# Edge attention of layer 2: target logits turned first, one spread moved to TensorE, the last batches and the norm rearranged

**Profiler page.** How to read it: one execution, slowest core, us unless ns; L and a number is a source line. 1 busy time by engine, 2 the same in 40 slices (tenths; PEclk the granted TensorE clock), 3 DMA queues, 4 the chain that set the end, 5 groups by cost and what they waited for, 6 DMA issues and landing times.

```text
span 935.0 us, 15392 instructions
## 1 busy us (share of the span) xinstructions
PE 859.6 (92%) x5599; PEld 682.9 (73%) x5599; DVE 440.5 (47%) x1408; ACT 282.1 (30%) x629; POOL 184.5 (20%) x185
## 2 busy tenths in 40 slices
PE   5899998899999999899987778999999999899798
PEld 4776656899999877689966667777887655566665
DVE  7988665522222330542367985422435152430623
ACT  4211462122222113233336983322111211115210
POOL 3101000122221200035425872000100300000231
PEclk9999999999999999999997999999999999799999
DMA  8303002288896603249542000343200100302796
GB/s 305 151 2 95 1 0 54 86 323 319 319 331 231 236 1 136 56 144 319 164 152 94 2 2 1 132 165 119 91 1 1 35 0 1 136 29 107 223 346 243
DMA packets 28007, 120.41 MB, mean 129 GB/s; under 512 B 5401, under 2 KB 10032, under 8 KB 20132
## 3 DMA queue, kind: packets, MB, share of 16 engines
q1 hardware_dynamic: 22372, 104.40, 31.4%
q0 software_dynamic: 5280, 14.95, 4.7%
q10 hardware_dynamic: 285, 0.13, 0.1%
HBM read 106.11 MB, written 13.36 MB: 128 GB/s over the span
## 4 chain that ended last, share of the span: by engine, by line
PE 69%; DVE 14%; issue 5%; DMA 5%; ACT 3%; POOL 1%; DVEq 1%; SPq 0%; POOLq 0%; ACTq 0%
PE PS L841 8%; PE PS L487 5%; PE PS L856 5%; PE PS L908 4%; PE PS L499 4%; PE PS L573 4%; PE PS L892 4%; PE PS L1292 3%; PE PS L932 2%; PE PS L983 2%; PE PS L453 2%; PE PS L972 2%; PE PS L648 2%; DMA arena<-flat_rows,route 2%; PE PS L470 2%
## 5 line engine op out<-in xcount | busy, mean ns | idle before, releaser
L453 PE MATMUL PS<-const 128*128 128x128 f32 x630 | 80.9, 283 | 4.8 <-DVE X L1382 2.1
L453 PEld LDWEIGHTS PS<-const 128*128 128x128 f32 x630 | 75.9, 196 | 9.0 <-DVE X L1382 2.9
L841 PE MATMUL PS<-HT,ring 128*128 128x128 f32 x680 | 79.1, 276 | 3.3 <-DVE HT L1536 1.7
L841 PEld LDWEIGHTS PS<-HT,ring 128*128 128x128 f32 x680 | 78.4, 192 | 4.6 <-issue 3.9
L2772 POOL DMA_INDIRECT slot_rows<-ST,route x41 | 41.4, 1010 | 151.3 <-ACT ST L2484 90.3
L2710 POOL TENSOR_TENSOR col<-col,power 125x4 f32<-125x4 f32 (+2 forms) x13 | 11.9, 917 | 299.6 <-DVE col L1375 219.5
L2810 POOL TENSOR_TENSOR arena<-arena,ring 125x625 f32<-125x625 f32 x40 | 55.6, 1420 | 26.5 <-ACT arena L2572 22.7
L1948 DVE TENSOR_TENSOR HT<-HT,PS 128x256 f32<-128x256 f32 (+1 forms) x51 | 19.1, 376 | 88.7 <-ACT HT L2473 70.5
L648 PE MATMUL PS<-HT 125*128 125x126 bf16 x530 | 41.3, 226 | 7.3 <-DVE HT L1761 7.2
L856 PE MATMUL PS<-ring,HT 128*128 128x256 f32 x204 | 46.8, 380 | 0.0
L648 PEld LDWEIGHTS PS<-HT 125*128 125x128 bf16 x530 | 31.3, 101 | 16.9 <-DVE HT L1761 16.1
(11 more groups left out here) (481 smaller groups left out, 1681.9 us busy)
## 6 DMA issues: line engine op xcount, KB each, us to landing
ring<-in_experts SPq DMA_DIRECT2D x17, 1386.0 KB, 6.4
ring<-in_experts SPq DMA_DIRECT2D x17, 768.0 KB, 6.4
ring<-in_experts SPq DMA_DIRECT2D x11, 1026.0 KB, 8.3
arena<-in_experts SPq DMA_DIRECT2D x10, 1024.0 KB, 9.3
ring<-in_experts SPq DMA_DIRECT2D x7, 1024.0 KB, 7.1
arena<-in_experts SPq DMA_DIRECT2D x6, 1026.0 KB, 8.4
arena<-in_gnn SPq DMA_DIRECT2D x5, 1024.0 KB, 5.8
ring<-in_experts SPq DMA_DIRECT2D x8, 513.0 KB, 3.8
```

Source lines behind the costliest of these rows:

```text
L453: pe.matmul(PS[:, bank, at:at + 128], ident, ident, start=True, stop=True)
L841: mm = pe.matmul(PS[:, bank, at:at + SLOTS], both[:, j, k, m * 128:(m + 1) * 128], xs[0][i % 2][:, k, :], start=(k == 0), stop=(k == KD - 1))
```

**Old kernel.**

| what | before |
|---|---|
| median of 3 runs | 937.11 us (936.68 to 937.33) |
| the profiled execution's own time | 936.82 us |
| its span in the trace | 935.0 us |
| TensorE busy | 859.6 us (92%) |
| VectorE busy | 440.5 us (47%) |
| ScalarE busy | 282.1 us (30%) |
| GpSimd busy | 184.5 us (20%) |
| granted clock, mean | 0.98 |

**Task.**

```python
x = x + _L2_gnn_ref(_layernorm(x), L2_gnn_W_u, L2_gnn_b_u, L2_gnn_W_v, src, dst)
x = x + _L2_ffn_ref(_layernorm(x)[None], L2_ffn_router_w, L2_ffn_w1, L2_ffn_b1, L2_ffn_w2, L2_ffn_b2)[0]
```

**Patch.**

1. TensorE's order behind the projection is now: the turn of the logits for VectorE, then the spread of head 0 for `masked`, then the spread of head 0 for `rise`. The spread for `masked` no longer begins on the first half of the logits.
2. The spread of head 1 is a TensorE matmul behind the turn of step 0, no longer a ScalarE copy.
3. VectorE makes `v4` ahead of the first `masked`, and does `count_edges` of the first steps ahead of the masked tiles of head 1 and 2 that stood before them.
4. Batch 3 of the sums is added behind the last `count_edges`; batch 4 uses other PSUM banks, and the statistics and the variance of tiles 0 to 2 are taken between its two parts.
5. The fill matmuls are 6 for 10 at the head of the loop, and 13 for 23 ahead of the next stage's transposes.

```diff
 (TensorE, layer2_gnn)
-                pe.wait_ge(act_free, n["a"] - 1)
-                for c0, c1 in ((0, 375), (375, 512), (512, N)):
-                    if c0 == 375:
-                        pe.wait_ge(act_free, n["a"])
-                    mm = pe.matmul(PF[0:TP, 1024 + c0:1024 + c1], ident[0:NX, 0:1].broadcast_to([NX, TP]), uvT[0:NX, c0:c1],
-                                   start=True, stop=True)
-                mm.then_inc(u_full, 1)
                 bank = dve_bank()
+                pe.wait_ge(act_free, n["a"])
                 for t in range(NT):
                     mm = pe.transpose(PS[0:TP, bank, t * 40:(t + 1) * 40], uvT[:, t * TP:(t + 1) * TP], ident[0:40, 0:40])
                 mm.then_inc(dve_full, 1)
+                def spread(h, at):
+
+                    for c0, c1 in ((0, 512), (512, N)):
+                        mm = pe.matmul(PF[0:TP, at + c0:at + c1], ident[0:NX, h:h + 1].broadcast_to([NX, TP]),
+                                       uvT[0:NX, c0:c1], start=True, stop=True)
+                    mm.then_inc(u_full, 1)
+
+                spread(0, 1024)
+                spread(0, 0)
                 emptied()
-                pe.wait_ge(act_free, n["a"])
-                for c0, c1 in ((0, 512), (512, N)):
-                    mm = pe.matmul(PF[0:TP, c0:c1], ident[0:NX, 0:1].broadcast_to([NX, TP]), uvT[0:NX, c0:c1],
-                                   start=True, stop=True)
-                mm.then_inc(u_full, 1)
                 steps = NX * NT
-                stay_busy(4, 10)
+                stay_busy(4, 6)
...
-                    if b == 4 and part == 0:
-                        pe.wait_ge(gat_y, 4)
+                    if b == 4:
+                        pe.wait_ge(shift_ready, NX + 1)
...
                 for i in range(steps):
+                    if i == 1:
+                        pe.wait_ge(shift_ready, 2)
+                        spread(1, 1024)
                     turn(i)
...
-                transposes(XN, busy=23)
+                transposes(XN, busy=13)
 (VectorE, layer2_gnn)
-                link(masked(0))
                 b = bank()
                 taken(dve.tensor_copy(vcol, PS[0:TP, b, 0:NT * 40].rearrange("p (t e) -> p t e", t=NT)[:, :, 32:40]))
                 own_banks()
                 dve.tensor_scalar(v4, vcol, 4.0, None, ALU.mult).then_inc(rising_ready, 1)
+                masked(0)
                 link(dve.tensor_scalar(v08, vcol, 0.8, None, ALU.mult))
...
-                ahead_of = {0: (5, 6), 1: (7, 8), 2: (9,), 3: (10, 11), 4: (12, 13), 5: (14,)}
+                ahead_of = {1: (5, 6), 2: (7, 8), 3: (9,), 4: (10, 11, 12), 5: (13, 14)}
...
-                    if i >= 13 and i % 8 == 5:
+                    if 13 <= i < 37 and i % 8 == 5:
                         dve.wait_ge(gat_turned, i // 8)
                         add_sums(i // 8 - 1, 0, 8).then_inc(gat_y, 1)
                 count_edges(steps - 1)
+                dve.wait_ge(gat_turned, 4)
+                add_sums(3, 0, 8)
                 dve.wait_ge(gat_turned, 5)
-                add_sums(4, 0, 6)
+                link(add_sums(4, 0, 6))
+                for t in range(3):
+                    ins = dve.bn_stats(stats[:, t, :], X[:, t, :])
+                link(ins)
+                variance(0, 3)
                 dve.wait_ge(gat_turned, 6)
                 ins = add_sums(4, 6, 8)
                 ins.then_inc(gat_taken, 1)
                 dve.wait_ge(gat_taken, 1)
+                for t in range(3, NT):
+                    ins = dve.bn_stats(stats[:, t, :], X[:, t, :])
+                link(ins)
...
-                layer_norm(X, XN, True)
+                layer_norm(X, XN, True, measured=True, split=3)
 (ScalarE, layer2_gnn)
-                    if i == 2:
-                        spread(1)
 (GpSimd)
-            rstd()
+            rstd_parts(3)
```

More of the change, by code:

```diff
@@ L1079, in turn_output @@
                     pe.wait_ge(gat_sums, b + part + 1)
-                    if b == 4 and part == 0:
-                        pe.wait_ge(gat_y, 4)
+                    if b == 4:
+                        pe.wait_ge(shift_ready, NX + 1)
                     for k in pairs:
-                        mm = pe.transpose(PS[0:TP, b % 2 if b < 4 else 1 - part, k * 128:(k + 1) * 128], sums_t[:, b % 2, k * TP:(k + 1) * TP],
+                        mm = pe.transpose(PS[0:TP, b % 2 if b < 4 else 2 + part, k * 128:(k + 1) * 128], sums_t[:, b % 2, k * TP:(k + 1) * TP],
                                           ident)
@@ L1389, in add_and_measure, with layer_norm @@
                 link(ins)
-            def layer_norm(src, dst, signal, measured=False, times=1.0, plus=1e-5):
+            def layer_norm(src, dst, signal, measured=False, times=1.0, plus=1e-5, split=NT - 1):
                 mv = col[:, 64:64 + NT * 2].rearrange("p (t s) -> p t s", t=NT)
                 if measured:
-                    variance(NT - 1, NT, times, plus)
+                    variance(split, NT, times, plus)
                 else:
@@ L1400, in layer_norm @@
                 for t in range(NT):
-                    if t == 0 or measured and t == NT - 1:
+                    if t == 0 or measured and t == split:
                         dve.wait_ge(rstd_ready, n["norm"] - (measured and t == 0))
@@ L2053, in add_sums @@
                 def add_sums(b, j0, j1):
-                    y = PS[0:TP, b % 2 if b < 4 else int(j0 == 0), :].rearrange("p (t c) -> p t c", c=64)
+                    y = PS[0:TP, b % 2 if b < 4 else 2 + int(j0 > 0), :].rearrange("p (t c) -> p t c", c=64)
                     den, rden = gate_flat[:, 80 + j0:80 + j1], gate_flat[:, 120 + j0:120 + j1]
@@ L2710, in rstd, with rstd_parts @@
                 pool.tensor_tensor(col[:, 8 + t0:8 + t1], col[:, t0:t1], power[:, t0:t1], ALU.pow).then_inc(rstd_ready, 1)
-            def rstd_parts():
-                rstd(0, NT - 1)
-                rstd(NT - 1, NT)
+            def rstd_parts(split=NT - 1):
+                rstd(0, split)
+                rstd(split, NT)
             def bias_to_x(bias, normed):
```

**Effect.** Slower: a run takes 0.63% more time than it did.

The changed kernel took 944.97 us (median of 7 runs, 938.56 to 945.61), the kernel before beside it 936.68 us (7 runs, 932.5 to 937.33): ratio 1.0063, 95% interval 1.0041 to 1.0086. It is slower, and outside the range. A second set of runs of both, made with the experiments, gave 941.08 us (12 runs, 938.79 to 946.86) against 937.64 us (29 runs): ratio 1.0031, interval 1.0015 to 1.0046.

What follows compares the result with a forecast made beforehand. It took VectorE, nearly always busy for some 40 us after the loop's head, as what counts there. Head 1.0 us plus end 0.4 us gave 1.4 us gained, 937.1 to 935.7 us, range 932.6 to 938.8.

Steps and rivals of the forecast that it cites:

- the strongest way to a slower time: Before the next stage: 13 fill matmuls leave TensorE idle about 2 us, clock falls, 2 to 4 us more; slower 0.20.
- The head of the loop: Loop head: VectorE begins its steady work earlier, head 1's spread moves to TensorE; 1.0 us gained, within 0.3 to 2.5.
- the first turn: Loop head: logits turned before the spreads, so the first turn comes 0.5 to 1 us earlier.
- The end of the loop and the norm: Loop end: moving batch 3's addition gives 0.4 us; its later place against the split norm hiding GpSimd's power comes out even.
- taking the turns of step 37 at once: Loop end: VectorE takes step 37's transposes without waiting behind batch 3's addition; 0.4 us gained.

Runs made afterwards that it cites:

- the new head alone: Changed kernel's head of the loop, with the end of the stage, the norm and the 23 fill matmuls of the kernel before; 938.09 us, ratio 1.0003.

**Why the prediction was wrong.**

**The main cause.** The changed kernel is slower because it has 13 matmuls for 23 as a fill ahead of the transposes of the next stage. With the 23 put back and all else left as changed, it took 936.68 us against 941.08 us, and 1.0006 (0.9982 to 1.0029) of the kernel before. With 13 put into the kernel before and nothing else, that took 944.43 us against 937.64 us, 1.0065 (1.0044 to 1.0085). Single runs spread by some 10 us, so the size is read from the traces: from the first normalized tile to the first expert's second layer the changed kernel took 14.85 and 14.91 us in two traces, and 10.42 us with the 23 put back. In the trace the fill of 3.07 us ends early, TensorE idles for 1.98 us, the granted clock falls to 0.50, the lower of its two levels (1.2 and 2.4 GHz), and the router's matmuls take 4.49 us for 2.39 and the first expert's 6.80 us for 4.48. All three traces with 13 show this fall, none of the five with 23. The Trainium skill, page "TensorE: Matmul & The Clock Gate", section "HAM oscillation — how this bites in real kernels", describes a wait of TensorE after which the next matmuls start at half the clock. The traces agree in this order of events, with 4.49 us for 2.39, though the transposes right behind the wait still ran at the upper level; the waits that the Trainium skill shows there are of 3 to 5 us, and here the fall came behind 1.98 us and 2.34 us.

**The step that failed: the weight given to the fill.** The prediction saw the gap of about 2 us, named the fall of the clock behind it, and priced it at 2 to 4 us more, ending near 939.3 us. But it kept this as the strongest way to a slower time, with a chance of 0.20 for slower, and left it out of the sum: the shorter fill stood there at nothing. The runs put 4.4 to 4.6 us there in the changed kernel and 5.5 us in the kernel before with the short fill, in three traces of three. The price was also a little low: the router's matmuls lost 2.1 us and the first expert's 2.3 us. That the fall was certain could not be read from the trace of before: of its three gaps of TensorE over 2 us (2.70 us up to 14.38 us, 2.69 us up to 501.97 us, 2.20 us up to 557.34 us) only the second had a fall behind it. Even one in three was a term of about 1 us by the forecast's own price. Why the fall came each time behind the short fill, and in only three of eight traces behind the gap of 2.2 us in the loop, stays open.

**The head of the loop, forecast as 1.0 us gained: not there.** The kernel with the new head alone ran at 1.0003 (0.9985 to 1.0022) of the kernel before. The early start came, and larger than said: the first turn began 2.2 us earlier behind the projection's first matmul in all five traces with the new head than in the trace of before (9.3 us for 11.5), where 0.5 to 1 us were forecast, though the first masked tile came 1.2 us later and not 0.7 us. The edge count of step 0 came after 10.2 to 10.8 us for 14.7 us, and the masked tiles of head 1 after 11.4 to 11.9 us in four traces, for 12.5 to 13.3 us with the old head, but after 13.2 us in the fifth, where head 1's spread met the lower clock.

The failed step is that such a start passes through the 40 steps. Of the 3.9 to 4.5 us at step 0, what was left at step 12 lay between 1.5 us gained and 1.2 us lost, and the edge count of step 36 stood no earlier: 78.3 to 81.4 us behind that matmul in five traces with the new head, 77.7 to 79.9 us in three with the old one. Two things took the lead back, as far as single traces show it. One is the transfer of the logits of heads 3 to 7, for which ScalarE now waited 1.40 to 4.18 us: at the same 10.2 us of the lower clock, step 12 came after 35.9 us with a wait of 1.40 us and after 37.4 us with one of 3.00 us. The other is the clock: with that transfer cut in two nobody waited for it and 1.4 us were left at step 12, but two falls further on, for one before, took them, and the kernel took 939.26 us, no faster than before. From step 12 to step 36 the time was 42.4 to 42.5 us with one fall of the clock, with the old head as with the new, 41.3 us without a fall and 44.0 and 44.1 us with two. Whether the new head also makes the falls more frequent (13.6 to 20.4 us at the lower level up to step 36, against 10.2 to 17.0 us) can't be told from so few traces, and stays open.

**The end of the loop and the norm, forecast as 0.4 us and even: nearly right.** From the edge count of step 36 to the first normalized tile the time went from 12.87 us to 12.22 to 12.24 us in all four traces of changed ends, 0.65 us less: 0.3 us from taking the turns of step 37 at once, as forecast, and 0.35 us from the last additions and the norm, where GpSimd's power is now hidden and the forecast had expected nothing. The normalized rows then came 0.15 us more spread out, so 0.5 us is left. It stands in all four traces and is too small for the medians.

**The rest of the first result was chance.** Of the 8.8 us between the two first spans, 3.96 us had arisen ahead of the stage, in code that did not change: the clock was at 0.91, 0.90 and 0.93 in the first three stretches of 20 us, and at 1.00 before. A second trace of the changed kernel showed one of its four early falls again and not the others, and the second set of runs gave the changed kernel 941.08 us for 944.97 us and put the change at 1.0031 (1.0015 to 1.0046). The forecast had no term for this, and its range of 3 us to each side was narrower than the spread of one kernel's single runs (938.6 to 946.9 us for the changed one).

**What to carry to other kernels.**

Matmuls that nobody reads can carry more time than the work around them: before one shortens a fill, one should work out from the rows where it ends and what TensorE does until the next real matmul, and where a gap of that size has preceded a fall of the clock even once, the price of the fall belongs in the sum, weighted by how often it came. In a loop that is balanced over four engines, an earlier start of one of them is no gain until the last step is seen to move; the first wait that is new behind it, here for a transfer, shows what takes it back. Two single traces should be compared mark by mark and not by their spans, and stretches whose code is the same show how much is chance.

**What the runs showed of the hardware.**

- The same instructions met falls of the clock at different places from execution to execution: a fall that began between 14 and 16 us stood in six of eight traces, falls at 26, 39 and 169 us in one, one at 396 us and one at 453 us in one each. The Trainium skill, page "TensorE: Matmul & The Clock Gate", section "Part 1: The HAM clock gate", says that the activity is judged on a time base that runs on without regard to the start of the kernel, so that the same kernel meets it differently from run to run. These falls agree with that.
- The fall behind the short fill did not vary: it was there in three traces of three, and it was 10.2 us long in the changed kernel's two traces and 13.7 us in the kernel before with 13. The idle time ahead of it was 1.98 us and 2.34 us. An idle time of 2.2 us in the loop stood in all eight traces and had a fall behind it in three. So a gap of about 2 us can be followed by a fall and need not be; what decides it is not shown here.
- The transfer of 1526 KB that brings five heads' logits to 125 partitions landed 19.4 us after its issue in the one chain of waits where it was followed (492.55 us to 511.93 us).
